# Softplus in one activation, a second pair of convolution buffers, z projected at step 11, output transfers one at a time

**Trace summary.** The page is one execution under the profiler, slowest core; times in us unless marked ns, Lnnn a source line. Parts: engine busy times, 40 slices in busy tenths (PEclk is TensorE's granted clock), DMA queues, the critical chain, the costliest instruction groups (busy, mean ns, idle before and its releaser), DMA issues.

```text
span 3161.3 us, 42383 instructions; the slowest of 8 cores (3131.3 to 3161.3 us)
## 1 busy us (share of the span) xinstructions
PE 2290.7 (72%) x12562; PEld 1134.8 (36%) x12562; DVE 2312.2 (73%) x2091; ACT 1683.5 (53%) x2318; POOL 1511.4 (48%) x740
## 2 busy tenths in 40 slices
PE   4877777788999999935676666766676666666656
PEld 1333333333444444422333333333333333333322
DVE  4556655665344433368999999998999999999855
ACT  2455555553111122126677676775777767665555
POOL 2000100000121111204888878888788887888823
PEclk8777667899999999957878878787688777777778
DMA  9223441062565565331544556545353343534631
GB/s 171 21 27 37 43 45 11 1 123 46 84 91 84 90 97 84 67 120 42 113 98 96 121 113 123 100 95 125 109 125 99 95 129 107 120 108 110 170 130 80
DMA packets 208708, 288.47 MB, mean 91 GB/s; under 512 B 73172, under 2 KB 94074, under 8 KB 208422
## 3 DMA queue, kind: packets, MB, share of 16 engines
q1 hardware_dynamic: 106322, 211.55, 25.7%
q0 software_dynamic: 101760, 74.00, 17.9%
q10 hardware_dynamic: 404, 0.21, 0.0%
HBM read 326.95 MB, written 36.70 MB: 115 GB/s over the span
## 4 chain that ended last, share of the span: by engine, by line
PE 40%; DVE 26%; issue 20%; ACT 12%; DVEq 1%; ACTq 1%; DMA 0%; POOLq 0%; POOL 0%; SPq 0%
DVE H L1862 11%; PE PS L1462 5%; PE PS L597 5%; PE PS L1071 4%; PE PS L1074 4%; PE PS L1129 3%; PE PS L1117 3%; ACT DA L1724 3%; PE PS L1513 3%; PE PS L1089 3%; PE PS L1523 2%; DVE XC L1826 2%; PE PS L439 1%; DVE DT L1835 1%; PE PS L642 1%
## 5 line engine op out<-in xcount | busy, mean ns | idle before, releaser
L1363 POOL TENSOR_TENSOR PR<-H,CRS 128x1024 bf16<-128x1024 bf16 x512 | 1197.3, 2380 | 246.8 <-DVE H L1862 218.9
L1513 PE MATMUL PS<-DG,UT 128*128 128x128 bf16 x4096 | 395.2, 254 | 468.3 <-DVE H L1862 466.4
L1724 ACT ACTIVATE DA<-DT,ACOL 128x1024 bf16<-128x1024 bf16 x512 | 574.9, 1148 | 79.1 <-DVE H L1862 71.1
L1862 DVE TENSOR_TENSOR_SCAN H<-DA,CARRY,PS 128x1024 bf16<-128x1024 bf16 x256 | 585.0, 2327 | 36.1 <-ACT DA L1724 24.0
L1862 DVE TENSOR_TENSOR_SCAN H<-DA,ZEROB,PS 128x1024 bf16<-128x1024 bf16 x256 | 587.3, 2329 | 31.4 <-ACT CARRY L1728 15.3
L1513 PEld LDWEIGHTS PS<-DG,UT 128*128 128x128 bf16 x4096 | 311.0, 114 | 721.2 <-issue 702.9
L1523 PE MATMUL PS<-PR,EYEB 128*128 128x512 bf16 x1024 | 391.5, 472 | 9.0 <-DVE YS L1870 5.6
L1164 DVE SCALAR_TENSOR_TENSOR X<-PS,X 128x1024 f32<-128x1024 f32 x160 | 195.5, 1222 | 194.5 <-PE PS L1129 180.8
L1462 PE MATMUL PS<-HLN,WIN 128*128 128x512 bf16 x1024 | 295.6, 433 | 18.7 <-ACT SPR L1702 16.9
L577 POOL DMA_DIRECT2D WHD<-L_attn_Wq x8 | 7.9, 989 | 458.0 <-PE PS L597 410.5
L597 PE MATMUL PS<-ZLN,WHD 128*128 128x512 bf16 x768 | 217.4, 445 | 2.1 <-DVE ZLN L417 1.4
(11 more groups left out here) (251 smaller groups left out, 3666.4 us busy)
## 6 DMA issues: line engine op xcount, KB each, us to landing
CRS<-bc_rows SPq DMA_DIRECT2D x512, 256.0 KB, 3.8
WEA<-L_ffn_w POOLq DMA_DIRECT2D x8, 2048.0 KB, 18.4
WEB<-L_ffn_w POOLq DMA_DIRECT2D x8, 2048.0 KB, 18.2
WIN<-wmsc SPq DMA_DIRECT2D x64, 256.0 KB, 4.7
WS<-L_ffn_sw POOLq DMA_DIRECT2D x24, 512.0 KB, 8.7
X<-x_in SPq DMA_DIRECT2D x8, 1024.0 KB, 15.2
wmsc<-L_attn_m_Win POOLq DMA_DIRECT2D x32, 256.0 KB, 15.5
RKD<-L_ffn_rhs SPq DMA_DIRECT2D x16, 512.0 KB, 7.6
```

The costliest lines, as they stand in the source:

```text
L1363: g.tensor_mul(PR[m % 4][:], H[m % 4][:], CRS[m % NCR][:]).then_inc(pr_g, 1)
L1513: mm = t.matmul(P2[m % 2][:, tt * 128:(tt + 1) * 128], UT[u % 2][:, tt * 128:(tt + 1) * 128], DG[:, sl * L + tt * 128:sl * L + (tt + 1) * ...
L1724: s.activation(DA[m % 4][:], DT[u % 2][:], AF.Exp, scale=ACOL[c // 2][:, dt * N + n:dt * N + n + 1]).then_inc(da_ok, 1)
L1862: v.tensor_tensor_scan(H[m % 4][:], DA[m % 4][:], P2[m % 2][:, :], ZEROB[:, 0:1] if c % 2 == 0 else CARRY[:, k:k + 1], ALU.mult, ALU.add). ...
```

**Starting point.**

| quantity | value |
|---|---|
| median of three runs | 3163.46 us (3142.95 to 3299.59) |
| profiled execution | 3162.87 us |
| span of its slowest core (core 3) | 3161.3 us |
| spans of the 8 cores | 3131.3 to 3161.3 us |
| busy TensorE / VectorE / ScalarE / GpSimd | 72% / 73% / 53% / 48% of the span |
| first and last start of a decay (the scan loop) | 1475.3 and 2987.2 us |
| VectorE busy in the scan loop, by slices of the page | 9 tenths or more in nearly all |
| chain that ended last, largest line | VectorE scan, line 1862, 11% |

**Reference program.**

```python
def _mamba(h, Win, Wconv, bconv, Wx, Wdt, bdt, Alog, Dp, Wout):
    xz = h @ Win
    x, z = jnp.split(xz, 2, axis=-1)
    xp = jnp.pad(x, ((0, 0), (D_CONV - 1, 0), (0, 0)))
    x = sum((xp[:, k:k + h.shape[1], :] * Wconv[None, None, :, k] for k in range(D_CONV))) + bconv
    x = jax.nn.silu(x)
    dbc = x @ Wx
    dt = jax.nn.softplus(dbc[..., :DT_RANK] @ Wdt + bdt)
    Bm = dbc[..., DT_RANK:DT_RANK + D_STATE]
    Cm = dbc[..., DT_RANK + D_STATE:]
    A = -jnp.exp(Alog)
    dA = jnp.exp(dt[..., None] * A)
    dBx = dt[..., None] * Bm[:, :, None, :] * x[..., None]

    def step(hc, ins):
        dA_t, dBx_t, C_t = ins
        hc = dA_t * hc + dBx_t
        y = jnp.einsum('bdn,bn->bd', hc, C_t)
        return (hc, y)
    ...
    y = (y + Dp * x) * jax.nn.silu(z)
    return y @ Wout
```

**Change tried.**

- The step size is computed on ScalarE in one Softplus activation that reads PSUM, adds the bias, and writes DT in bf16, at step 4 of the unit before. Before, ScalarE did Abs and Relu at step 3 and Exp and Ln at step 4, and VectorE added the two results into DT; that addition is gone. U = DT * x stays on VectorE, at step 5.
- The two fp32 tiles that this frees become the second buffers of XZB and XC for all chunks, not only for the first.
- In units that are neither pre nor outs, TensorE projects z at steps 11 and 12, not at 13 and 14. The silu of z stays where it was.
- TensorE's waits for the step size, by which PB2 comes free, now wait for the Softplus (step 4) and no longer for Abs and Relu (step 3).
- The eight output transfers of a chunk are issued one after each of the products of steps 11, 12, 13 and 14 of unit 0, and then at steps 4 and 11 of units 1 and 2; before, four at step 13 of unit 0 and four at step 1 of unit 1.

The tile of constants has another name, nothing else about it changes; that part of the diff is left out.

```diff
...
@@ -206,10 +206,8 @@
         A = Map(nc, R0 + 32768, R0 + 65536)
         XS = [A.tile(f"XS{i}", KT * L, BF16) for i in range(2)]
         A = region(96)
-        SPL = A.tile("SPL", L + 4, F32)
-        SPR = A.tile("SPR", L, F32)
-        XZB = A.tile("XZB", L + 4, F32)
-        XC = A.tile("XC", L, F32)
+        XZB = [A.tile(f"XZB{i}", L + 4, F32) for i in range(2)]
+        XC = [A.tile(f"XC{i}", L, F32) for i in range(2)]
         WIN = [A.tile(f"WIN{i}", KT * 128, BF16) for i in range(3)]
         DBC = [A.tile(f"DBC{i}", L, BF16, 64) for i in range(2)]
         BTF = A.tile("BTF", 128, F32)
...
@@ -1380,12 +1378,10 @@
                 product(m)
                 if n == 2 and u >= 1:
                     gate_z(u - 1)
-                if c >= 1 and dt == 0 and n == 13:
-                    for j in range(4):
-                        add_out(c - 1, j)
-                if c >= 1 and dt == 1 and n == 1:
-                    for j in range(4, 8):
-                        add_out(c - 1, j)
+                if c >= 1 and dt == 0 and n in (11, 12, 13, 14):
+                    add_out(c - 1, n - 11)
+                if c >= 1 and dt in (1, 2) and n in (4, 11):
+                    add_out(c - 1, 2 * dt + 2 + n // 8)
             gate_z(NU - 1)
 
         def scan_sync(y):
...
@@ -1487,7 +1483,7 @@
                 mm.then_inc(dp_mm, 1)
 
             def turn_u(u):
-                t.wait_ge(dt_v, 2 * u + 2)
+                t.wait_ge(dt_v, u + 1)
                 for tt in range(8):
                     mm = t.transpose(PTB[1][:, tt * 128:(tt + 1) * 128], U[:, tt * 128:(tt + 1) * 128], EYEB[:])
                 mm.then_inc(ut_mm, 1)
...
@@ -1541,7 +1537,6 @@
             dbc_half(0, 1)
             rates(0)
             turn_b(0, YP[:, 0:QC].bitcast(BF16))
-            t.wait_ge(sp_s, 2)
             turn_u(0)
             t.wait_ge(bt_ok, 1)
             inject(0)
...
@@ -1563,7 +1558,7 @@
                     rates(u + 1)
                 if pre:
                     if n == 1:
-                        t.wait_ge(sp_s, 4 * (u + 1) + 2)
+                        t.wait_ge(sp_s, u + 2)
                     if n in (1, 2):
                         in_half(win_index(u, 0), c + 1, 0, 4 * (n - 1), 4 * n)
                     if n in (3, 4):
...
@@ -1602,9 +1597,9 @@
                     if c < 3 and dt == 5:
                         t.wait_ge(dbc_ok, 2 * (c + 2))
                     else:
-                        t.wait_ge(sp_s, 4 * (u + 1) + 2)
+                        t.wait_ge(sp_s, u + 2)
                     turn_u(u + 1)
-                if n == 13:
+                if n == (13 if pre or outs else 11):
                     if pre:
                         t.wait_ge(xz_s, 3 * i0 + 5)
                     elif c < 3 and dt == 5:
...
@@ -1614,7 +1609,7 @@
                     elif last:
                         t.wait_ge(z_ok, u)
                     in_half(win_index(u, 2 if pre else 0), c, 0, 0, KT)
-                if n == 14:
+                if n == (14 if pre or outs else 12):
                     if pre:
                         t.wait_ge(xz_s, 3 * i0 + 6)
                         if (c + 1) % 2 == 0:
...
@@ -1640,17 +1635,13 @@
                 s.mul(ACOL[dr][:], ACOL[dr][:], -1.0).then_inc(acol_ok, 1)
             s.wait_ge(acol_ok, 4)
             s.wait_ge(zeros_ok, 2)
-            XZs, XCs = [XZB, SPL], [XC, SPR]
 
             def x_evict(i, idx, half, src=PB2):
                 c, dt = divmod(i, KT)
-                xz, xc = (XZs[i % 2], XCs[i % 2]) if i < 8 else (XZB, XC)
+                xz, xc = XZB[i % 2], XC[i % 2]
                 s.wait_ge(xp_mm, 2 * idx + half + 1)
                 if half == 0:
-                    if i >= 8:
-                        s.wait_ge(cv_op, 3 * i)
-                        s.wait_ge(xs_ok, i)
-                    elif i >= 2:
+                    if i >= 2:
                         s.wait_ge(cv_op, 3 * (i - 1))
                         s.wait_ge(xs_ok, i - 1)
                     if c >= 2 and dt == 0:
...
@@ -1669,7 +1660,7 @@
                 s.wait_ge(cv_op, 3 * (i + 1))
                 if c >= 2 and dt == 0:
                     s.wait_ge(o_mm, 8 * (c - 1))
-                s.activation(XS[c % 2][:, dt * L:(dt + 1) * L], (XCs[i % 2] if i < 8 else XC)[:], AF.Silu,
+                s.activation(XS[c % 2][:, dt * L:(dt + 1) * L], XC[i % 2][:], AF.Silu,
                              bias=MBC[c // 2][:, dt:dt + 1]).then_inc(xs_ok, 1)
 
             def dbc_evict(c, half):
...
@@ -1689,23 +1680,12 @@
                         s.wait_ge(dg_a, 8 * (c - 1))
                 s.copy(BTF[:], src[:, 0:128]).then_inc(bt_ok, 1)
 
-            def rates_in(u):
+            def softplus(u):
                 c, dt = divmod(u, KT)
-                bias = MBC[c // 2][:, KT + dt:KT + dt + 1]
                 s.wait_ge(dp_mm, u + 1)
-                if u >= 1:
-                    s.wait_ge(dt_v, 2 * u - 1)
-                else:
-                    s.wait_ge(cv_op, 24)
-                    s.wait_ge(xs_ok, 8)
-                s.activation(SPL[:, 0:L], PB2[:, :], AF.Abs, bias=bias).then_inc(sp_s, 1)
-                s.activation(SPR[:], PB2[:, :], AF.Relu, bias=bias).then_inc(sp_s, 1)
-
-            def softplus(u):
-                s.wait_ge(sp_s, 4 * u + 1)
-                s.activation(SPL[:, 0:L], SPL[:, 0:L], AF.Exp, scale=-1.0).then_inc(sp_s, 1)
-                s.wait_ge(sp_s, 4 * u + 3)
-                s.activation(SPL[:, 0:L], SPL[:, 0:L], AF.Ln, bias=C_ONE).then_inc(sp_s, 1)
+                if u >= 2:
+                    s.wait_ge(dt_v, u - 1)
+                s.activation(DT[u % 2][:], PB2[:, :], AF.Softplus, bias=MBC[c // 2][:, KT + dt:KT + dt + 1]).then_inc(sp_s, 1)
 
             def ut_evict(u):
                 s.wait_ge(ut_mm, u + 1)
...
@@ -1720,7 +1700,7 @@
                     s.wait_ge(sc_v, m - 3)
                     carry(m - 4)
                 if n == 0:
-                    s.wait_ge(dt_v, 2 * u + 1)
+                    s.wait_ge(sp_s, u + 1)
                 s.activation(DA[m % 4][:], DT[u % 2][:], AF.Exp, scale=ACOL[c // 2][:, dt * N + n:dt * N + n + 1]).then_inc(da_ok, 1)
 
             def carry(m):
...
@@ -1756,7 +1736,6 @@
             dbc_evict(0, 0)
             dbc_evict(0, 1)
             bt_evict(0, YP[:, 0:QC].bitcast(BF16))
-            rates_in(0)
             softplus(0)
             decay(0)
             decay(1)
...
@@ -1775,8 +1754,6 @@
                     z_silu(u - 1)
                     if pre_before:
                         x_silu(8 * ((u - 1) // KT + 1) + 2 * ((u - 1) % KT - 1) + 1)
-                if n == 3 and not last:
-                    rates_in(u + 1)
                 if n == 4 and not last:
                     softplus(u + 1)
                 if pre and n in (5, 7):
...
@@ -1826,19 +1802,13 @@
                 v.scalar_tensor_tensor(xc[:], xz[:, k:k + L], w[:, dt * 4 + k:dt * 4 + k + 1], xc[:],
                                        ALU.mult, ALU.add).then_inc(cv_op, 1)
 
-            def step_size(u, k):
+            def step(u):
                 c, dt = divmod(u, KT)
-                if k == 0:
-                    v.wait_ge(sp_s, 4 * (u + 1))
-                    if u >= 2:
-                        v.wait_ge(da_ok, N * (u - 1))
-                    v.scalar_tensor_tensor(DT[u % 2][:], SPL[:, 0:L], 1.0, SPR[:], ALU.mult, ALU.add).then_inc(dt_v, 1)
-                else:
-                    v.wait_ge(dt_v, 2 * u + 1)
-                    v.wait_ge(xs_ok, u + 1)
-                    if u >= 1:
-                        v.wait_ge(ut_mm, u)
-                    v.tensor_mul(U[:], DT[u % 2][:], XS[c % 2][:, dt * L:(dt + 1) * L]).then_inc(dt_v, 1)
+                v.wait_ge(sp_s, u + 1)
+                v.wait_ge(xs_ok, u + 1)
+                if u >= 1:
+                    v.wait_ge(ut_mm, u)
+                v.tensor_mul(U[:], DT[u % 2][:], XS[c % 2][:, dt * L:(dt + 1) * L]).then_inc(dt_v, 1)
 
             def diagonal(c, n):
                 if c >= 1 and n >= 2:
...
@@ -1883,8 +1853,7 @@
             v.wait_ge(bt_ok, 1)
             for n in range(4):
                 diagonal(0, n)
-            step_size(0, 0)
-            step_size(0, 1)
+            step(0)
             for m in range(NU * N):
                 u, n = divmod(m, N)
                 c, dt = divmod(u, KT)
...
@@ -1895,8 +1864,8 @@
                     diagonal(0, 4 + m)
                 if n == 2 and u >= 1:
                     gate(u - 1)
-                if n in (4, 5) and u + 1 < NU:
-                    step_size(u + 1, n - 4)
+                if n == 5 and u + 1 < NU:
+                    step(u + 1)
                 if pre and 7 <= n < 10:
                     conv(i0, n - 7)
                 if pre and n >= 14:
...
```

More of the change, by code:

```diff
@@ L89, in build_program @@
         ONESF = M.tile("ONESF", 128, F32)
-        CONST = M.tile("CONST", 8, F32)
+        CO5 = M.tile("CO5", 8, F32)
         SELZ = M.tile("SELZ", 256, BF16, 30)
@@ L107, in build_program @@
```

(10 more changed lines are left out.)

**Predicted.** VectorE was taken to set the pace in the scan loop. The terms of 65 us (addition) and 30 us (z) gave 3163 less 95, 3068, put at 3072 us; range 3040 to 3112 with 8 chances in 10.

**Effect.** The edit saved 2.5% of the run time.

The changed kernel is faster: the ratio to the kernel before is 0.9746, with a 95% interval of 0.9699 to 0.9794, so 2.5% or some 80 us.

A forecast was written before the change was run, and what follows sets the result against it.

The forecast's parts named there:

- z's projection: End of the 17 plain units: z two steps earlier removes the scan's 2.05 us wait; 35 us, of which 30 counted.
- the addition taken off VectorE: Scan loop, 32 units: the addition into DT, 2234 ns in the mean, leaves VectorE; 71 us on the path, 65 counted.
- the way to slower: Softplus's table loads on the path (82 us), TensorE starving the scan in pre units (36 us): 3186 us; chance 0.03.
- Two table loads nearly eat it up, but off the path: ScalarE: one activation replaces four of about 1.10 us; two 1.28 us loads nearly cancel that saving, off the path.
- The long additions beside the transfers: VectorE's addition beside output transfers: some long ones may turn up elsewhere, so 65 us counted of 71.
- GpSimd doesn't bind yet: Plain unit: GpSimd's products and gating make some 38 us, the unit shrinks to about 39 us; no more to gain.
- The second buffers bring nothing: The second buffers of XZB and XC bring nothing, as the convolutions keep their steps.

**Why the prediction came out as it did.**

The forecast was 3072 us, 91 less than the 3163 of before; the changed kernel took 3064 to 3066 us. The gain was less, 80 us by the ratio 0.9746, as the kernel before took 3139 to 3149 us in most of the runs compared and not 3163. Of the two terms of the forecast one, z's projection, was right. The other, the addition taken off VectorE, was mis-sized: it was counted at 65 us and brought 25 to 31. The transfers, which had no term, brought 9 to 15 us, and some 10 us came outside the units counted here. So it is in part luck that the sum lies so near: the term that was too large, the gains that had no term and a start that was taken too high offset one another.

**The main cause.** The kernel became faster because the scans no longer wait for a decay held up by z at the end of a plain unit (29 us), because VectorE no longer adds up the step size (25 to 31 us when the costs of its replacement are taken off), and because the output transfers no longer go out four in a row (9 to 15 us). The scan loop (31 units from the first gating to the last) became 69.4 us shorter, 1464.5 to 1395.1 us, in three parts. With Softplus and its buffers alone it was 24.9 us shorter than before; with the transfers spread as well another 15.3 us (1439.6 to 1424.3); with z moved to step 11 as well the last 29.2 us (1424.3 to 1395.1). Taken away from the full change, the spread transfers are worth 8.7 us, which leaves 31.5 us for Softplus. Some 10 us of the 80 lie outside these unit lengths: about 3 are the start of the loop (from the copy of B to the first scan 19.0 us before and 16.2 after, core 0), about 3 are the first unit up to its gating (51.6 us before and 49.1 after, core 4), and the rest wasn't followed.

The sums over VectorE's timelines close on the same figure. The addition took 63 us away, 34 us of waits for ScalarE went, and the diagonal tiles took 5.5 us less; 23 us of waits for TensorE, 8.5 us of U and 2 us of waits for GpSimd came. That is 69 us.

**z's projection, counted at 30 us: right.** The step was that ScalarE, idle 6.00 us for z at the end of a plain unit, made the next decay late, and the scan waited 2.05 us for it. With z put back alone the wait of 2.05 us stood there again, and the kernel took 3095 us against 3065; the loop was 29.2 us longer.

**The addition off VectorE, counted at 65 us: the mechanism is there, the size isn't.** The step was that all of its 71 us are on the path and nearly all come back. The addition did go, 63 us by the sums over units (12 at 2.26, 13 at 2.02, 3 at 1.22, 3 at 1.97), but Softplus alone gave 24.9 us of loop. That step failed in size, because some 28 of the 63 us were no work of the addition's (1.20 us where GpSimd was idle) but waiting for GpSimd, of which some 20 passed on to U, and because VectorE came to wait for TensorE:
- *TensorE waits longer for PB2.* In the units that also project the next chunk (pre units) TensorE waits, in program order, until the step size has been read out of PB2, a tile of PSUM. Before, that was after Abs and Relu at step 3; now it is after a table load and Softplus at step 4. TensorE's waits for it rose from 16.9 to 27.4 us (core 3), VectorE's waits for TensorE from 0.83 to 2.08 us a pre unit, and a pre unit without transfers takes 49.7 us where it took 49.8. With Softplus moved to step 3 the pre units fell by 0.64 us, with Exp in its place (no table loads) by 1.22 us, with both no further. So it is shown that the later release and above all the table load ahead of it hold them. The forecast had this wait only as the way to slower, at 3 us a pre unit, and nothing of it in the sum; it cost 1.25.
- *The units with the output projection* lost as much, but not by PB2. VectorE's waits for TensorE in these 3 units rose from nothing to 1.96 us, and TensorE didn't wait for the step size in any of them. Rid of the addition, VectorE comes to its sum with the first output product before TensorE is through with it; 1.35 of the 1.96 us stand there. With Exp in Softplus's place at step 3 the waits in these units were no shorter, 2.31 us. One of them in the changed kernel (core 3):

```profile
1839.67 3.09 PE L1526 MATMUL PS<-WOUT,XS 128*128 128x512 bf16 x8
...
1842.95 0.75 DVE L1847 SCALAR_TENSOR_TENSOR XZB<-XZB,R1P,PS 128x512 f32<-128x512 f32 x1 [1.57 <-PE PS L1526]
```
- *U became longer.* U, the step size times x on VectorE, had no term. It took 0.66 us before, 1.31 us in the mean over the cores with Softplus alone and 0.92 us in the whole change. Over the units that is some 20 us with Softplus alone (0.83 x 13, 0.64 x 12, 0.70 x 3), 12 of them in the three units in which it stood behind a lot of four transfers. The rows show why: each U of the changed kernel that took over 0.7 us started beside a product or gating of GpSimd and ended 0.55 us after one, as the additions had ended 1.08 us after one (240 of 256). In the kernel before the addition waited for GpSimd's product, and GpSimd then had no operation under way as U began (247 of 256 times). The Trainium skill, "GPSIMD Engine Reference", section on architecture, states that GpSimd's read and write ports to SBUF are shared with VectorE; the rows agree, with 0.66 us for U where GpSimd stood waiting as it started, 1.35 beside a product and 3.73 behind a lot of transfers. No run moves U away from GpSimd's product by itself.

**"Two table loads nearly eat it up, but off the path": half right.** Softplus does need its own table, 2 x 1.28 us a unit. Off the path holds for the plain units (units with no work for another chunk; 39.08 us with and without the loads); in the pre units they cost 1.22 us each, 14.6 us in the loop.

**The long additions beside the transfers.** The forecast took off 6 us for overlap and for long ones that "may turn up elsewhere". They did where the lots of four were kept: U took up to 5.8 us in the addition's place with the transfers alone put back, and 12 us over three units with Softplus alone. With the transfers spread they went. Spreading had no term of its own, though it gave 8.7 us in the full kernel and 15.3 us where z was still late.

**"GpSimd doesn't bind yet": held.** A plain unit was forecast at 39 us and takes 39.1 us in the mean of the 13 measured, with VectorE waiting under 0.1 us a unit for products.

**"The second buffers bring nothing": not tried by itself.** They came with Softplus, whose step size needs the old tiles no longer; no row read here shows a wait that they ended in the loop.

**What to carry to other kernels.**

When a step leaves the engine that sets the pace, ask who waits in program order for its replacement: a shared PSUM tile that is released one step and one table load later costs the very units in which another engine has work queued behind it. The busy time of an operation can hold a wait for a neighbour: here an addition of 1.2 us stood in the rows with 2.2, and when it went, the next operation with its inputs in SBUF took over part of that wait. So look for the shortest row of an operation before counting its mean as gain. And a wait of 2 us that stands in every unit is worth as much as an operation of 2 us: it may be removed by moving the producer alone.

**What the runs showed of the hardware.**

- Four output transfers in a row on GpSimd take 4.85 us together, and the product and the gating after them show 4.76 us each, not 2.12; VectorE's next operation with two SBUF inputs was drawn out to 3.73 and up to 5.8 us. Scans, of which one input lies in PSUM, kept their 2.35 us beside the same lot. One transfer took 0.85 us.
- A VectorE operation whose inputs both lie in SBUF, when it was drawn out by products or gatings of GpSimd, ended a fixed time after the last of them: U, 0.66 us long by itself, 0.54 to 0.57 us after it, and the addition, 1.20 us long by itself, 1.08 to 1.09 us after it, however long they had stood there (up to 8.3 us). Beside the issue of one output transfer alone U kept its 0.66 us.
- Softplus on 128x1024 takes 1.11 us from PSUM to bf16, as much as Exp there (1.10 us, read in the run with Exp in its place); its price is the two loads of 1.28 us.
- Two-input VectorE operations in unit 7, the diagonal tiles, shrank too, from 11.36 to 9.53 us a unit, without having been changed: one of 3.13 us stood beside a product of GpSimd before and ended 1.08 us after it, and takes 1.30 us in the changed kernel.
